# Graph layer with routed and scattered edges: 34 routed turns instead of 32, and the scattered groups spread over the steps

**Trace summary.** One profiled execution on the slowest core, in us unless ns is written; L12 is line 12 of the kernel. 1 busy time (PEld: TensorE's weight loads), 2 busy tenths in 40 slices (PEclk: granted clock), 3 DMA queues, 4 the chain that ended last, 5 costly groups with the idle time before them and its releaser, 6 DMA issues.

```text
span 2092.6 us, 44338 instructions
## 1 busy us (share of the span) xinstructions
PE 1736.4 (83%) x14437; PEld 1541.5 (74%) x14437; DVE 1764.4 (84%) x4539; ACT 1084.7 (52%) x2581; POOL 1654.4 (79%) x997
## 2 busy tenths in 40 slices
PE   2588888888888888888888988888888888889860
PEld 1477778777777788777777877777778777778760
DVE  5588888889888888898888888898888888988744
ACT  2365555555555555555555555555555555555510
POOL 4188888888888888888888888888888888888880
PEclk7799999999999999999999999999999999999975
DMA  8655555555555555555555555555555555655436
GB/s 224 217 101 84 81 91 75 92 83 84 91 82 84 92 76 93 82 85 91 82 86 88 77 90 83 84 92 82 82 87 82 87 88 83 92 76 79 53 34 248
DMA packets 302227, 196.94 MB, mean 94 GB/s; under 512 B 111012, under 2 KB 268981, under 8 KB 301480
## 3 DMA queue, kind: packets, MB, share of 16 engines
q0 software_dynamic: 139968, 63.11, 33.0%
q1 hardware_dynamic: 160396, 126.30, 22.6%
q10 hardware_dynamic: 1626, 4.59, 0.8%
HBM read 114.20 MB, written 80.31 MB: 93 GB/s over the span
## 4 chain that ended last, share of the span: by engine, by line
PE 52%; DVE 20%; DMA 9%; issue 9%; POOL 5%; ACT 1%; SPq 1%; POOLq 0%; DVEq 0%; ACTq 0%
PE Mr_ps L1057 14%; PE Or_ps L1067 13%; DVE area_x L829 8%; DMA table<-area_g,index 8%; PE R_ps L1034 8%; PE Ys_ps L1009 7%; PE Ms_ps L999 6%; POOL table L656 5%; PE TC_ps L1048 3%; DVE OH L815 2%; DVE xb_sb L837 2%; DVE area_x L820 2%; DVE rank L801 1%; DVE area_g L757 1%; DVE xb_sb L960 1%
## 5 line engine op out<-in xcount | busy, mean ns | idle before, releaser
L656 POOL DMA_INDIRECT table<-area_g,index x972 | 1633.3, 1680 | 373.5 <-issue 215.0
L1057 PE MATMUL Mr_ps<-area_x 125*128 125x128 f32 x3136 | 470.7, 289 | 203.4 <-DVE area_x L829 198.8
L1057 PEld LDWEIGHTS Mr_ps<-area_x 125*128 125x128 f32 x3136 | 390.3, 193 | 300.4 <-DVE area_x L829 289.5
L837 DVE TENSOR_TENSOR xb_sb<-xb_sb,Or_ps 128x384 f32<-128x384 f32 (+1 forms) x480 | 281.4, 586 | 227.9 <-PE Or_ps L1067 224.0
L1067 PE MATMUL Or_ps<-G_r,area_x 128*128 128x128 f32 x3136 | 446.5, 281 | 16.6 <-DVE xb_sb L837 16.6
L829 DVE SCALAR_TENSOR_TENSOR area_x<-ramp,area_x 125x128 f32<-125x128 f32 x1568 | 451.4, 345 | 0.0
L1034 PE MATMUL R_ps<-OH,pay 128*101 128x512 bf16 (+1 forms) x1920 | 439.4, 338 | 3.2 <-DVE OH L815 2.4
L548 ACT COPY area_x<-Mr_ps 128x384 f32<-128x384 f32 (+1 forms) x480 | 244.1, 509 | 338.7 <-PE Mr_ps L1057 330.0
L1067 PEld LDWEIGHTS Or_ps<-G_r,area_x 128*128 128x128 f32 x3136 | 393.6, 194 | 19.1 <-issue 19.1
L815 DVE TENSOR_SCALAR OH<-wide,pos,valid 128x1226 bf16<-128x1226 f16 x640 | 388.7, 608 | 0.1
L519 ACT COPY area_g<-Ys_ps 128x387 f32<-128x387 f32 x324 | 156.3, 482 | 396.2 <-DMA table<-area_g,index 331.2
(11 more groups left out here) (114 smaller groups left out, 1005.9 us busy)
## 6 DMA issues: line engine op xcount, KB each, us to landing
src_bc<-src_by_chunk_rows SPq DMA_DIRECT2D x162, 384.0 KB
ea_s<-in_edge_attr_dram SPq DMA_DIRECT2D x162, 96.0 KB
table<-area_g,index POOLq DMA_INDIRECT x972
ea_r<-in_edge_attr_dram SPq DMA_DIRECT2D x32, 320.0 KB
table<-zeros SPq DMA_DIRECT2D x3, 3136.0 KB, 17.1
G_s<-g_rows SPq DMA_DIRECT2D x162, 32.0 KB, 3.4
area_h<-table SPq DMA_DIRECT2D x7, 448.0 KB, 6.7
area_x<-table SPq DMA_DIRECT2D x7, 448.0 KB, 10.4
```

What stands on the lines that cost most here:

```text
L656: pool.indirect_dma_start(tables[r], bass.IndirectOffsetOnAxis(index[:, s, k:k + 1], 0), rows[:, s, k, 0:F], None, bounds_check=bound, oob ...
L837: dve.tensor_tensor(xb_sb[:, h0:h0 + k, :], xb_sb[:, h0:h0 + k, :], Or_ps[:, 0:k * P].rearrange("p (k c) -> p k c", c=P), ALU.add).then_in ...
L1057: last = pe.matmul(Mr_ps[:, i * P:(i + 1) * P], XT[0:SLOTS, (par + s) % 2, h0 + i - HIS[s], 0:P], LW[0:SLOTS, (par + 1 + j) % 2, i, :], st ...
```

**Starting point.**

- median of 3 runs: 2098.59 us
- profiled execution, its span: 2094.43 us, 2092.6 us
- TensorE (PE) busy: 1736.4 us (83%)
- VectorE (DVE) busy: 1764.4 us (84%)
- ScalarE (ACT) busy: 1084.7 us (52%)
- GpSimd (POOL) busy: 1654.4 us (79%), 972 scatters of 1680 ns
- 800 to 1200 us: PE, DVE, POOL: 354.15, 355.60, 337.39 us busy of 400
- granted TensorE clock there: 1.00

**Reference program.**

```python
h = jnp.maximum(_layernorm(x, axis=-1), 0.0)            # x: 6250 nodes x 128
# src, dst: 206250 edges, sorted by dst; edge_attr: 206250 x 32; norm = edge_weight
agg   = jax.ops.segment_sum(norm[:, None] * h[dst], src, num_segments=6250)
agg_e = jax.ops.segment_sum(norm[:, None] * edge_attr, src, num_segments=6250)
return x + jnp.concatenate([agg, agg_e], axis=1) @ W + b
```

**Change tried.**

`TURNS` goes from 32 to 34, so 87040 edges are routed and 119210 scattered, in 156 groups. Group g stands in step `g * 172 // 156`, so that 16 of the 172 steps that may hold a group have none: 15 of these in turns 1 to 33, the other in the last turn, which held two groups and now holds one. Slots and semaphore counts of a group go by its own number instead of the step. Every pass is now written out (the first one already was), and the starts of the turns' windows are reduced from 68 parts instead of 128.

```diff
-TURNS = 32
+TURNS = 34
...
+    GROUP_STEPS = TURNS * STEPS + 2
...
-        def scatters(n, s):
-            return not isinstance(n, int) or n * STEPS + s < NG
+        group_of_step = {g * GROUP_STEPS // NG: g for g in range(NG)}
+        def group_at(n, s):
+            return group_of_step.get(n * STEPS + s)
...
 # TensorE; the other engines in the same way
                 for s in range(STEPS):
-                    j, k = PER * s, RC * s
-                    if scatters(n, s):
-                        sum_same(n, par, s, 0)
+                    j, k, g = PER * s, RC * s, group_at(n, s)
+                    if g is not None:
+                        sum_same(g, 0)
...
 # GpSimd
-                    if not scatters(n, s):
-                        break
+                    g = group_at(n, s)
+                    if g is None:
+                        continue
```

More of the change, by code:

```diff
@@ L43, in gnn_kernel @@
     NG = -(-S_EDGES // GROUP)
-    HALF_NG = NG // 2
+    HALF_NG = -(-NG // 2)
+    NG2 = 2 * HALF_NG
+    PARTS = 2 * TURNS
+    GROUP_STEPS = TURNS * STEPS + 2
     PAD = NG * GROUP - S_EDGES
@@ L61, in gnn_kernel @@
     COUNTS = [(0, 2), (2, 2), (4, 1)]
-    BASES = TURNS + NG
+    BASES = TURNS + NG2
     ZCOL = NP * F // P // 8
     RAMP = -(-N // WIN_S)
-    assert F == P and D == 32 and FULL_P == P - 1 and 0 <= PAD < GROUP and 4 * TURNS == P and NG % 2 == 0 and TURNS * STEPS < NG <= TURNS * STEPS + STEPS
+    assert F == P and D == 32 and FULL_P == P - 1 and 0 <= PAD < GROUP and PARTS <= P and STEPS < NG <= GROUP_STEPS
     tables = [nc.dram_tensor(f"table{r}", (NP, F), F32).ap() for r in range(TABLES)]
@@ L257, in gnn_kernel @@
         sent = sem("sent")
-        slot_taken = sem("slot_taken")
         u_set = sem("u_set")
@@ L295, in gnn_kernel, with one_pass @@
                   *((s, NB * (TURNS + 1)) for s in (LW_set, Mr_ready, Mr_set, O_ready, O_added))]
-        def scatters(n, s):
-            return not isinstance(n, int) or n * STEPS + s < NG
+        group_of_step = {g * GROUP_STEPS // NG: g for g in range(NG)}
+        def group_at(n, s):
+            return group_of_step.get(n * STEPS + s)
         def after(eng, s, value):
-            if not isinstance(value, int) or value > 0:
+            if value > 0:
                 eng.wait_ge(s, value)
-        def one_pass(eng, head, turn, drain, written_out):
+        def one_pass(eng, head, turn, drain):
             head()
[L308 to L319, removed]
+            for n in range(TURNS + 1):
+                turn(n, n % 2)
             drain()
@@ L373, in clear_table, with load_group @@
                 sp.dma_start(flat, zeros[:].unsqueeze(1).to_broadcast([P, 8, ZCOL])).then_inc(table_set[r], 16)
-            def load_group(s, group):
-                last = isinstance(group, int) and group == NG - 1
+            def load_group(group):
+                s = group % STEPS
+                last = group == NG - 1
                 e0 = E - GROUP if last else group * GROUP + E0
@@ L382, in load_group, with load_window @@
                 sp.dma_start(src_bc[:, s, :], src_dram[bass.ds(group * GROUP, GROUP)].partition_broadcast(P)).then_inc(edges_in[s], 16)
-            def load_window(s, group):
+            def load_window(group):
+                s = group % STEPS
                 at = sp.value_load(base_i[0:1, bass.ds(group + TURNS, 1)], min_val=0, max_val=N)
@@ L418, in _, with turn @@
             sp.wait_ge(by_chunk_out, 16)
[L420 to L423, removed]
+            def turn(n, par):
                 for s in range(STEPS):
-                    if s == 0 and not (fixed and n > TURNS - 3):
+                    if s == 0 and n < TURNS - 2:
                         sp.wait_ge(pay_set, n + 1)
-                        sp.sem_inc(slot_taken, 1)
                         load_redges(par, n + 2)
-                    if s == 1:
-                        if not (fixed and n < 2):
+                    if s == 1 and n < TURNS:
+                        if n >= 2:
                             sp.wait_ge(O_ready, n * NB)
-                            sp.sem_inc(slot_taken, 1)
                         load_rwindow(par, n)
[L434 to L438, removed]
+                    g = group_at(n, s)
+                    if g is not None and g + STEPS < NG:
+                        sp.wait_ge(index_set, g + 1)
+                        load_group(g + STEPS)
+                        load_window(g + STEPS)
             def one(main):
@@ L445, in head @@
                     for s in range(STEPS):
-                        load_group(s, s)
-                        load_window(s, s)
-                one_pass(sp, head, turn, lambda: None, main)
+                        load_group(s)
+                        load_window(s)
+                one_pass(sp, head, turn, lambda: None)
             all_passes(sp, one)
@@ L469, in _ @@
                 act.dma_start(to[0:most], of[E0:E0 + most * 2 * GROUP].rearrange("(p r c) -> p r c", r=2, c=GROUP)).then_inc(done, 16)
-                act.dma_start(to[most:HALF_NG, 0, :], of[None, E0 + most * 2 * GROUP:E0 + (NG - 1) * GROUP]).then_inc(done, 16)
-                act.dma_start(to[most:HALF_NG, 1, :], of[None, E - GROUP:E]).then_inc(done, 16)
+                for r in range(2):
+                    e0 = min(E0 + (most * 2 + r) * GROUP, E - GROUP)
+                    act.dma_start(to[most:HALF_NG, r, :], of[None, e0:e0 + GROUP]).then_inc(done, 16)
             act.dma_start(w_last[None, PAD:GROUP], edge_weight[None, E - GROUP + PAD:E]).then_inc(w_out, 16)
@@ L500, in _, with scale, copy_Ms @@
             copy_hT(QUADS - 1)
-            def scale(g, es, xs):
+            def scale(g):
+                xs = g % 2
                 act.wait_ge(X_set, g + 1)
                 for k in range(CH):
-                    last = act.activation(X_s[:, xs, k, 0:WIN_S], X_s[:, xs, k, 0:WIN_S], ACT.Copy, scale=w_s[:, es, k:k + 1])
+                    last = act.activation(X_s[:, xs, k, 0:WIN_S], X_s[:, xs, k, 0:WIN_S], ACT.Copy, scale=w_s[:, g % STEPS, k:k + 1])
                 last.then_inc(XW_set, 1)
-            def copy_Ms(n, s, i):
-                k, B = BATCHES[i][1], n * (2 * STEPS) + 2 * s + i
+            def copy_Ms(g, i):
+                k, B = BATCHES[i][1], 2 * g + i
                 act.wait_ge(Ms_ready, B + 1)
@@ L512, in copy_Ms, with copy_rows @@
                 act.copy(M_s[0:KS, i, 0:k, :], Ms_ps[0:KS, 0:k * P].rearrange("p (k c) -> p k c", c=P)).then_inc(Ms_set, 1)
-            def copy_rows(n, s, i):
-                (k0, k), B = BATCHES[i], n * (2 * STEPS) + 2 * s + i
+            def copy_rows(g, i):
+                (k0, k), B = BATCHES[i], 2 * g + i
                 act.wait_ge(Y_ready, B + 1)
                 if i == 0:
-                    after(act, sent, n * STEPS + s - 3)
-                act.copy(rows[:, s, k0:k0 + k, :], Ys_ps[:, 0:k * C1].rearrange("p (k c) -> p k c", c=C1)).then_inc(rows_set, 1)
+                    after(act, sent, g - 3)
+                act.copy(rows[:, g % STEPS, k0:k0 + k, :], Ys_ps[:, 0:k * C1].rearrange("p (k c) -> p k c", c=C1)).then_inc(rows_set, 1)
             def pieces_1(m, par):
@@ L531, in keep_slots @@
                 act.wait_ge(R_ready, n * PE_CH + RC * (gi + 1))
-                if gi == 0 and not (isinstance(n, int) and n < 2):
+                if gi == 0 and n >= 2:
                     act.wait_ge(T_ready, n * STEPS)
@@ L539, in copy_T @@
                 act.wait_ge(T_ready, n * STEPS + s + 1)
-                if not (isinstance(n, int) and n == 1 and s < 2):
+                if n > 1 or s >= 2:
                     act.wait_ge(Mr_ready, n * NB + PER * (s - 1 if s >= 2 else s + STEPS - 1) - (NB if s < 2 else 0))
@@ L548, in copy_Mr, with turn @@
                 act.copy(M_r[:, (par + 1 + j) % 2, 0:k, :], Mr_ps[:, 0:k * P].rearrange("p (k c) -> p k c", c=P)).then_inc(Mr_set, 1)
[L550 to L555, removed]
+            def turn(n, par):
+                two = n > 0
+                before = n > 1
+                prep = n < TURNS - 1
+                routes = n < TURNS
                 for s in range(STEPS):
-                    j, t = PER * s, n * STEPS + s
+                    j, g, after_g = PER * s, group_at(n, s), group_at(n, s + 1)
                     if s and two:
@@ L561, in turn @@
                         copy_Mr(n - 1, 1 - par, NB - 1)
-                    if scatters(n, s):
-                        copy_Ms(n, s, 0)
+                    if g is not None:
+                        copy_Ms(g, 0)
                     if two:
                         copy_T(n, par, s)
-                    if scatters(n, s):
-                        copy_rows(n, s, 0)
-                        copy_Ms(n, s, 1)
+                    if g is not None:
+                        copy_rows(g, 0)
+                        copy_Ms(g, 1)
                     if prep and s == 0:
@@ L574, in turn @@
                         copy_Mr(n, par, j)
-                    if scatters(n, s):
```

(141 more changed lines are left out.)

25 lines of the change are left out of this document (12 added, 13 removed).

**Estimate beforehand.** The prediction took the TensorE and VectorE loop, 59.4 us a turn, as the bound, with GpSimd barely keeping pace. It summed +118.8 - 40 - 3 - 5 to about +70 us: 2167 us, between 2115 and 2190.

**After the run.** Slower: a run takes 5.3% more time than it did.

The changed kernel took 2208.5 us (median of 4 runs, 2204.55 to 2209.57) against 2096.82 us for the kernel before on the same chip: a ratio of 1.0527, 95% interval [1.0494, 1.056], or some 112 us slower. The direction was forecast, the size was not: 2167 us was predicted, and 2190 us was the upper bound. Spans of the profiled executions are 2206.6 and 2092.6 us, +114.0.

The account below looks back on a forecast made before the run.

Parts of the forecast that it names:

- the price of a turn: Main stretch, TensorE and VectorE loop: 59.4 us a turn without the scatter's brake, so two added turns cost +118.8 us.
- what an empty step saves: 15 steps inside the turns lose their group: TensorE's part, 2.7 us per step, comes off the chain, 40 us.
- the 5 us for VectorE's part: Empty steps: VectorE's part of a group also goes, which may shorten the wait for weights, some 5 us in all.
- the 3 us for the last turn: Last turn: it loses one of its two groups, saving about 3 us more.
- the backlog of GpSimd: Main stretch: GpSimd's scatters hold ScalarE, but only 2.3 us in 400 reach TensorE; the backlog vanishes, hardly felt.
- the other side: Main stretch: scatters set the pace, six groups fewer take 71 us off, about 2028 us; faster by over 1%: 0.06.

**Why the prediction was right in direction and wrong in size.**

**The main cause.** The kernel is slower because two routed turns (2560 edges in five steps each) were added, and a turn costs 59.4 us, within 0.6 us, with or without a scattered group in one of its steps. Two turns are +118.8 us; with 32 turns and every other edit kept the kernel took 2094.1 us, a ratio of 0.9993 [0.9967, 1.002].

**Right: the price of a turn.** It was read from a stretch early in the kernel before, where no scatter held anything back (59.41 us from a copy to the same one five steps later). Undisturbed turns of the changed kernel take 59.4 us too.

**Wrong: what an empty step saves.** The prediction took TensorE's 2.7 us of group work out of the 15 steps inside the turns that lose their group, as if that work stood alone on the chain, for 40 us, and 5 us more for VectorE's part. The 14 such steps in turns 1 to 31 saved 1.2 us in all. This is 44 us of forecast that did not come, and it alone puts the time above the range. (Three of the 14 ran 1.2 us longer at a reduced TensorE clock, 14.3 against 13.1 us; without that the 14 would have saved some 5 us, still a ninth of the forecast.) The chain of waits had listed TensorE's group work piece after piece, and that was true of the time spent; but beside it, from VectorE's add to its next weights, ran a second way of 4.0 us that was less than 0.5 us shorter than TensorE's 4.4 us. With the group gone TensorE stood idle for those weights (0.95 us in one such step). With VectorE's 2.3 us of placing one-hots and first weights also left out in these steps, they became 2.1 us shorter each; left out in steps with a group it gave 0.1 us at most in the second to fifth of a turn. In these four neither engine's work alone sets a step; in the first step of a turn it gave 1.9 us, so there VectorE's way is the longer one even with a group.

**Wrong: the 5 us for VectorE's part.** A group's VectorE work lies in the neighbouring steps (the matrices X and S that TensorE multiplies in the step before, its index in the step after), so an isolated empty step does not get it.

**Wrong: the 3 us for the last turn.** It held one group instead of two, and from the last routed step to the end the kernel took 122.7 us instead of 118.5. TensorE's granted clock fell to the lower level of 1.2 GHz 16 us into this stretch instead of 29; that this is the reason was not tried by itself.

**Too small: the backlog of GpSimd.** It was called hardly felt, from 2.3 us of TensorE's waits in 400. In 29 turns of the kernel before, 1732.7 us instead of 1722.6, 10 us went in lumps of 1 to 3 us in five turns, four of them with 14 to 17 us of ScalarE's waits for the scatter instead of 11; the changed kernel has no such waits and won those 10 us. Where a group stands in every step of these 29 turns, such lumps come back: 5 us in the run with 32 turns and every other edit kept, 7 us with the groups packed into the first steps of 34 turns. The start and the end of the kernel took the gain back, 4 us each.

**Refuted: the other side.** The prediction's rival was that the scatters set the pace; six groups fewer would then have brought 2028 us. GpSimd had 36 us less to do, waited up to 11.5 us for an index, and the kernel was 112 us slower.

**The spreading.** With the 156 groups in the first 156 steps and none after, the kernel took 2202.24 us, a ratio of 1.0504 [1.0445, 1.0564] against 1.0527 [1.0494, 1.056]: no difference that can be measured. A turn without any group took 56.0 us there instead of 59.4 (the last one, which prepares no further turn, 53.95 us where the kernel before took 58.57), so even then five groups are worth only 3.4 to 4.6 us, 0.7 to 0.9 each. TensorE is busy 41.5 us and VectorE 43.4 us of the 56.0: the turn is a loop of copies, sums and weights that wait for each other in turn, and the groups mostly fill its gaps.

The Trainium skill, in Perfetto Trace Analysis, section Identifying the Most-Contended Engine, says to optimize first the engine with the highest occupancy, TensorE being judged by its useful work and its weight loads instead; its next section, Optimization Strategy, says to find that engine's gaps and the semaphore that ends them. This case agrees with the second more than the first: VectorE has the highest share (84%; TensorE's weight loads are at 74%), yet making VectorE lighter in steps with a group gave 0.1 us at most in four of a turn's five steps, and only the gaps showed which wait would come up next.

**What to carry to other kernels.**

When work is taken out of a loop of several engines, do not take its duration on the chain as the gain: here 2.7 us a step on the chain gave 0.1 us. The gain ends at the next longest way between the same two points, so measure that way too (here 4.0 us beside 4.4). Find in which steps of a software pipeline the other engines do their part of that work: if it is elsewhere, the step does not shrink. And price two kinds of work by what a unit adds to the loop, here 56 us for 2560 routed edges and 0.7 to 0.9 us for 768 scattered ones that fill gaps, as long as the scatter keeps up.

**What the runs showed of the hardware that was not expected.**

The granted clock of TensorE fell inside the main stretch of the changed kernel, which otherwise ran at 1.00, in three steps without a group. In one of them, after a stretch of 4.6 us in which TensorE was busy 1.71 us, waiting for VectorE, it was 0.57 for 4 us, mostly the lower of its two levels, and that step was 14.4 us long; the same kind of step at 1.00 was 13.1. The Trainium skill, in TensorE: Matmul & The Clock Gate, section What's actually happening, says that the throttled clock is the default and that activity releases it; the trace agrees, with 1.00 back in the following stretch.

The last turn, thin in work, is where the clock fell in every kernel. From ScalarE's last copy of routed slots to the end five of the six kernels took 118 to 126 us, and the clock left 1.00 between 6 and 29 us after that copy. The run in which VectorE left out work in the steps without a group took 101.7 us, with the clock at 1.00 for 44 us. The same matmuls kept TensorE busy for 34.8 us there and 49.5 us in the changed kernel, 15 of the 21 us between the two. Four of the five steps of this turn were made lighter in that run, so what kept the clock up, and what part of the 21 us is the clock's, was not tried apart.
